# Vision-transformer block with eight experts: the expert layers issued in runs of four instead of runs of two

## What was changed

The order becomes four first layers and then four second layers, the first layers being four experts ahead. The first layers rotate over three pairs of PSUM banks, the second layers over two banks. `gelu` has eight buffers instead of four. To make room in SBUF, three tiles of the attention stage join the pixel tiles in the region that the expert stage reuses.

```diff
         x2 = [sb(f"x2_{p}", [P, T]) for p in range(2)]
-        gelu = [sb(f"gelu{b}", [P, 2, T]) for b in range(4)]
         wb = [sb(f"wb{p}", [P, E, T]) for p in range(2)]
+        gelu = [sb(f"gelu{e}", [P, 2, T]) for e in range(E)]
...
-        z1_banks = [psum[:, 0:2, :], psum[:, 2:4, :]]
-        y_bank = banks[4:8]
+        GROUP = E // 2
+        z1_banks = [psum[:, 0:2, :], psum[:, 2:4, :], psum[:, 4:6, :]]
+        y_bank = banks[6:8]
...
                 def first_layer(u, p, e):
                     if e == 0:
                         pe.wait_ge(x2_ready, u + 1)
-                    wait(pe, gelu_ready, E * u + e - 1)
+                    wait(pe, gelu_ready, E * u + (e - 2 if e > 2 else min(e, 1) - 1))
...
                 def second_layer(u, p, e):
                     pe.wait_ge(gelu_ready, E * u + e + 1)
-                    wait(pe, weighted_ready, E * u + e - 3)
+                    wait(pe, weighted_ready, E * u + e - 1)
                     for half in range(2):
-                        last = nc.tensor.matmul(y_bank[e % 4][D * half:D * half + D, 0:T], w2_sb[:, e, :],
-                                                gelu[e % 4][:, half, :], start=True, stop=True)
+                        last = nc.tensor.matmul(y_bank[e % 2][D * half:D * half + D, 0:T], w2_sb[:, e, :],
+                                                gelu[e][:, half, :], start=True, stop=True)
                     last.then_inc(y_done, 1)
 
                 def quad(u, p, has_next, _):
-                    for e in range(0, E, 2):
-                        for d in range(2):
-                            if e + 2 < E:
-                                first_layer(u, p, e + 2 + d)
+                    for e in range(0, E, GROUP):
+                        for d in range(GROUP):
+                            if e + GROUP < E:
+                                first_layer(u, p, e + GROUP + d)
                             elif has_next:
                                 first_layer(u + 1, 1 - p, d)
-                        for d in range(2):
+                        for d in range(GROUP):
                             second_layer(u, p, e + d)
...
                 def gelus(u, p, e):
                     act.wait_ge(z1_done, E * u + e + 1)
-                    wait(act, y_done, E * u + e - 3)
-                    nc.scalar.activation(gelu[e % 4][:, :, :], z1_banks[e % 2][:, :, 0:T], ACT.Gelu,
+                    wait(act, y_done, E * u + e - 7)
+                    nc.scalar.activation(gelu[e][:, :, :], z1_banks[e % 3][:, :, 0:T], ACT.Gelu,
                                          bias=b1_full[:, e:e + 1]).then_inc(gelu_ready, 1)
```

More of the change, by code:

```diff
@@ L105, in vit_block_program @@
         z = [sb(f"z{p}", [P, T]) for p in range(2)]
-        xnT = [sb(f"xnT{p}", [C, 2, 2, P]) for p in range(2)]
-        probs = [sb(f"probs{b}", [C, 2, N]) for b in range(2)]
-        probsT = [sb(f"probsT{b}", [C, 2, N]) for b in range(2)]
         nmax = sb("nmax", [C, 4, 2])
@@ L195, in steps, with sb_early @@
                 step(t, t % 2, stages(t))
-        with ExitStack() as pixels:
-            xt = [pixels.enter_context(nc.sbuf_tensor(f"xt{p}", [P, KC, 2, 2 * PATCHES], f32)) for p in range(2)]
+        with ExitStack() as early:
+            def sb_early(name, shape):
+                return early.enter_context(nc.sbuf_tensor(name, shape, f32))
+            xt = [sb_early(f"xt{p}", [P, KC, 2, 2 * PATCHES]) for p in range(2)]
+            xnT = [sb_early(f"xnT{p}", [C, 2, 2, P]) for p in range(2)]
+            probs = [sb_early(f"probs{b}", [C, 2, N]) for b in range(2)]
+            probsT = [sb_early(f"probsT{b}", [C, 2, N]) for b in range(2)]
         x2 = [sb(f"x2_{p}", [P, T]) for p in range(2)]
-        gelu = [sb(f"gelu{b}", [P, 2, T]) for b in range(4)]
         wb = [sb(f"wb{p}", [P, E, T]) for p in range(2)]
+        gelu = [sb(f"gelu{e}", [P, 2, T]) for e in range(E)]
         weighted = [sb(f"weighted{b}", [P, T]) for b in range(2)]
         result = [sb(f"result{p}", [P, T]) for p in range(2)]
-        z1_banks = [psum[:, 0:2, :], psum[:, 2:4, :]]
-        y_bank = banks[4:8]
+        GROUP = E // 2
+        z1_banks = [psum[:, 0:2, :], psum[:, 2:4, :], psum[:, 4:6, :]]
+        y_bank = banks[6:8]
         x2_ready = sem("x2_ready")
@@ L471, in first_layer @@
                         pe.wait_ge(x2_ready, u + 1)
-                    wait(pe, gelu_ready, E * u + e - 1)
+                    wait(pe, gelu_ready, E * u + (e - 2 if e > 2 else min(e, 1) - 1))
                     for half in range(2):
                         a, b = D * half, D * half + D
-                        last = nc.tensor.matmul(z1_banks[e % 2][:, half, 0:T], w1_gamma[a:b, e, :], x2[p][a:b, :],
+                        last = nc.tensor.matmul(z1_banks[e % 3][:, half, 0:T], w1_gamma[a:b, e, :], x2[p][a:b, :],
                                                 start=True, stop=True)
@@ L503, in _ @@
                 pe.wait_ge(expert_weights_loaded, 16 * 3)
-                first_layer(0, 0, 0)
-                first_layer(0, 0, 1)
+                for e in range(GROUP):
+                    first_layer(0, 0, e)
                 quads(pe, quad)
@@ L602, in quad @@
                     for e in range(E):
-                        if e + 2 < E:
-                            gelus(u, p, e + 2)
+                        if e + GROUP < E:
+                            gelus(u, p, e + GROUP)
                         elif has_next:
-                            gelus(u + 1, 1 - p, e + 2 - E)
+                            gelus(u + 1, 1 - p, e + GROUP - E)
                 steps(act, step)
                 act.preload_act_table_set("gelu_and_others")
-                gelus(0, 0, 0)
-                gelus(0, 0, 1)
+                for e in range(GROUP):
+                    gelus(0, 0, e)
                 quads(act, quad)
@@ L865, in weigh_expert @@
                     wait(dve, sum_ready, E * u + e - 1)
-                    nc.vector.scalar_tensor_tensor(weighted[e % 2][:, :], y_bank[e % 4][:, 0:T], b2_sb[:, e:e + 1],
+                    nc.vector.scalar_tensor_tensor(weighted[e % 2][:, :], y_bank[e % 2][:, 0:T], b2_sb[:, e:e + 1],
                                                    wb[p][:, e, :], ALU.add, ALU.mult)\
```

## The program it belongs to

```python
def _L0_ffn_ref(x, gamma, beta, Wr, br, W1, b1, W2, b2):
    ...
    xn = (x - mu) * jax.lax.rsqrt(var + EPS) * gamma + beta
    logits = jnp.einsum('bsd,de->bse', xn, Wr) + br
    top_vals, top_idx = jax.lax.top_k(logits, K)
    w = jax.nn.softmax(top_vals, axis=-1)
    w_full = jnp.einsum('bsk,bske->bse', w, jax.nn.one_hot(top_idx, E, dtype=w.dtype))
    y = jnp.zeros(x.shape[:-1] + (DOUT,), x.dtype)
    for e in range(E):
        h = jax.nn.gelu(jnp.einsum('bsd,dh->bsh', xn, W1[e]) + b1[e], approximate=False)
        y_e = jnp.einsum('bsh,hd->bsd', h, W2[e]) + b2[e]
        y = y + y_e * w_full[..., e, None]
    return y
```

## Where the time went without the edit

| what | value |
|---|---|
| time, median of 3 runs | 874.62 us |
| the profiled execution's own time | 872.72 us |
| its span (first to last instruction) | 870.2 us |
| mean granted TensorE clock | 0.973 of full speed |
| TensorE busy, whole span | 825.2 us (95%) |
| VectorE busy | 696.1 us (80%) |
| ScalarE busy | 514.7 us (59%) |
| from 600 to 700 us: TensorE / VectorE / ScalarE busy | 100.00 / 73.44 / 58.02 us, clock 1.00 |

### One profiled run, no edit

How to read it: one execution, slowest core, us unless ns; L and a number is a source line. 1 busy time by engine, 2 the same in 40 slices (tenths; PEclk the granted TensorE clock), 3 DMA queues, 4 the chain that set the end, 5 groups by cost and what they waited for, 6 DMA issues and landing times.

```text
span 870.2 us, 18392 instructions
## 1 busy us (share of the span) xinstructions
PE 825.2 (95%) x5014; PEld 399.8 (46%) x5014; DVE 696.1 (80%) x1812; ACT 514.7 (59%) x1186; POOL 148.6 (17%) x260
## 2 busy tenths in 40 slices
PE   4999999999999999999986699999999999999997
PEld 2455555555555555555552233333334333433342
DVE  1589999999999999999983577777777777777776
ACT  1376676766766667667654355555555555555553
POOL 0123323233233332332321000000000000000000
PEclk9899999999999999999976799999999999999999
DMA  9445455364453544635000866776667766677662
GB/s 358 172 196 221 137 205 196 142 224 157 179 220 129 211 178 158 224 137 200 1 4 21 178 145 146 167 157 146 143 144 162 161 145 148 143 154 167 153 142 58
DMA packets 28541, 137.64 MB, mean 158 GB/s; under 512 B 15456, under 2 KB 19808, under 8 KB 20448
## 3 DMA queue, kind: packets, MB, share of 16 engines
q1 hardware_dynamic: 28512, 137.29, 54.5%
HBM read 130.00 MB, written 7.26 MB: 158 GB/s over the span
## 4 chain that ended last, share of the span: by engine, by line
PE 77%; DVE 12%; issue 6%; DMA 2%; SPq 1%; ACT 1%; DVEq 1%; POOL 0%; ACTq 0%
PE psum L475 22%; PE psum L483 21%; PE psum L321 12%; PE psum L371 7%; PE psum L385 3%; PE psum L359 3%; DVE nmax L682 3%; PE psum L429 3%; PE psum L406 2%; DVE sq_lo L766 1%; DVE xnT L831 1%; SPq L262 1%; DMA wb<-w_rows 1%; DVE is_max L713 1%; PE psum L418 1%
## 5 line engine op out<-in xcount | busy, mean ns | idle before, releaser
L598 ACT ACTIVATE gelu<-psum,b_full 128x788 f32<-128x788 f32 x256 | 221.2, 914 | 171.9 <-PE psum L475 171.8
L866 DVE SCALAR_TENSOR_TENSOR weighted<-psum,b_sb,wb 128x394 f32<-128x394 f32 x256 | 160.7, 628 | 114.8 <-PE psum L483 85.0
L475 PE MATMUL psum<-x,w_gamma 64*128 64x394 f32 x1024 | 207.1, 523 | 2.8 <-ACT gelu L598 2.5
L483 PE MATMUL psum<-gelu,w_sb 128*64 128x394 f32 x1024 | 200.0, 512 | 7.3 <-DVE weighted L866 7.3
L321 PE MATMUL psum<-xt,tok_w_sb 128*64 128x392 f32 x768 | 154.9, 514 | 7.3 <-DMA xt<-x_in 7.3
L475 PEld LDWEIGHTS psum<-x,w_gamma 64*128 64x128 f32 x1024 | 89.0, 188 | 118.7 <-ACT gelu L598 79.2
L882 DVE TENSOR_TENSOR result<-weighted,result 128x394 f32<-128x394 f32 x224 | 125.4, 560 | 0.1
L483 PEld LDWEIGHTS psum<-gelu,w_sb 128*64 128x64 f32 x1024 | 62.8, 137 | 128.4 <-issue 96.4
L524 ACT ACTIVATE probs<-psum,nmax 99x197 f32<-99x197 f32 x256 | 109.4, 435 | 15.4 <-DVE nmax L682 11.8
L907 POOL TENSOR_TENSOR probs<-probs,rsums 99x394 f32<-99x394 f32 x64 | 54.8, 856 | 209.8 <-DVE rsums L687 209.8
L938 POOL COPY x<-xn_store 128x394 f32 (+1 forms) x32 | 16.5, 517 | 352.7 <-PE psum L475 352.7
(11 more groups left out here) (92 smaller groups left out, 920.4 us busy)
## 6 DMA issues: line engine op xcount, KB each, us to landing
xt<-x_in SPq DMA_DIRECT2D x31, 2352.0 KB, 8.6
wb<-w_rows SPq DMA_DIRECT2D x64, 788.0 KB, 9.0
tokens_out<-result SPq DMA_DIRECT2D x32, 197.0 KB, 8.0
w_rows<-w_turned SPq DMA_DIRECT2D x192, 4.0 KB, 5.4
xt<-x_in SPq DMA_DIRECT2D x3, 784.0 KB, 7.0
h_store<-w_in SPq DMA_DIRECT2D x1, 512.0 KB, 6.4
w_rows<-w_turned SPq DMA_DIRECT2D x32, 0.2 KB, 3.8
w_rows<-w_turned SPq DMA_DIRECT2D x32, 0.4 KB, 3.7
```

The source lines that it names most:

```text
L475: last = nc.tensor.matmul(z1_banks[e % 2][:, half, 0:T], w1_gamma[a:b, e, :], x2[p][a:b, :], start=True, stop=True)
L483: last = nc.tensor.matmul(y_bank[e % 4][D * half:D * half + D, 0:T], w2_sb[:, e, :], gelu[e % 4][:, half, :], start=True, stop=True)
L598: nc.scalar.activation(gelu[e % 4][:, :, :], z1_banks[e % 2][:, :, 0:T], ACT.Gelu, bias=b1_full[:, e:e + 1]).then_inc(gelu_ready, 1)
L866: nc.vector.scalar_tensor_tensor(weighted[e % 2][:, :], y_bank[e % 4][:, 0:T], b2_sb[:, e:e + 1], wb[p][:, e, :], ALU.add, ALU.mult)\
```

## Timing with the edit

Change in run time: +5.1%.

The kernel after takes 919.42 us, the median of 4 runs (916.27 to 922.03), against 873.83 us for the kernel before on the same occasions (4 runs, 872.95 to 876.72): a ratio of 1.0514, 95% interval 1.0463 to 1.0565. It is 5.1% slower. The four runs of the kernel after fall into two pairs, 916.3 and 916.9 us at a mean granted clock of 0.975 and 922.0 us twice at 0.963, so the median lies between them. The profiled execution took 916.9 us; it has a span of 915.1 us and a mean granted clock of 0.975 (before: 870.2 us and 0.973).

The account below looks back on a forecast made before the run. TensorE was taken to bound the expert stage. Four experts were to take 6.65 us (second layers 3.7, first layers 2.95) against 6.00, 64 times, 42 us more, with the attention stage unchanged: 916 us, range 896 to 932.

Parts of the forecast that it names:

- The saving at the turns: Between first and second layers on TensorE: half of the turns go, 0.35 us less for four experts, 64 times, 22 us.
- The wait of the third and fourth second layer: Second layers' run: third starts at 1.7 us instead of 1.32, fourth at 2.9 instead of 1.98, end at about 3.7.
- The first layers: Run of four first layers: 2.64 + 0.20 us and some 0.1 us for the fourth, awaiting the first Gelu's banks: 2.95 us.
- The strongest way to the other side: VectorE frees the two banks early enough that TensorE never stops; turns saved give about 853 us; faster by over 0.5%: 0.08.

## Afterwards

### Why the prediction was right

The prediction was 916 us in a range of 896 to 932, against 919.42 measured. Its mechanism is the one that the runs show. That the round of four experts came out within 0.01 us (6.65 forecast, 6.66 measured) is in part luck: two small errors in it cancel, as told below.

**Main cause.** With two PSUM banks for a run of four second layers, the third and the fourth wait until VectorE has weighed the first and the second. Four experts take 6.66 us instead of 6.00, and 64 such rounds make 42 of the 44 us by which the expert stage grew. With the order of two and two put back alone, and all banks and buffers left as changed, the kernel took 877.1 us (ratio to before 1.0013, interval 0.9983 to 1.0043). With the one addition that VectorE did between its first and second weighing moved to the end of the run before, and nothing else, it took 886.4 us. With VectorE's work cut to 48 of 394 columns as well, so that four second layers ran through in 2.82 us, the kernel with runs of four took 859.9 us (0.982 of before).

**The saving at the turns.** The prediction took 0.15 and 0.20 us for the two turns from one layer to the other, read off as what 1.47 and 1.53 us hold beyond four pairs of instructions at 0.33 us, and 0.35 us saved in a round. Four second layers that never wait took 2.80 to 2.82 us where two runs of two took 2.94, and four first layers 2.85 to 2.90 instead of 3.06: 0.12 to 0.14 and 0.16 to 0.21 us. At their upper ends the two make the 0.35 of the forecast. The round of 5.71 us, with VectorE's work cut to 48 columns, gives 0.29 together, since its first layers took 2.89 us with a small wait for the first Gelu in them. The term was right; a kernel with all its waits for VectorE gone gets 16 us of its 22. The Trainium skill, on the page "TensorEngine Tiling (Array Packing)", section "Tiling Modes", says that a change of tiling mode drains TensorE, not a mere change of tile. First layers here use 64 rows by 128 columns of the array and second layers 128 rows by 64 columns; the traces agree with a price at each change of mode, and give it as 0.12 to 0.21 us. No run tells a drain from another cost that the turn may have.

**The wait of the third and fourth second layer.** Forecast were starts at 1.7 and 2.9 us after the start of the run, and its end at 3.7. The trace has 1.70, 2.91 and 3.72 for the runs of experts 4 to 7. The 0.15 us that the prediction put between the end of a weighing and the next layer's start, as an estimate for which no row of before stood, measured 0.14 and 0.15. In the runs of experts 0 to 3 everything is 0.08 or 0.09 us later: the first weighing begins 1.01 us after the run's start instead of 0.93, and the run takes 3.81. The program makes VectorE wait for one more semaphore there, that of the router's weights; that this is the reason was not tested. The average is 3.77 us, 0.07 more than forecast.

**The first layers.** Forecast 2.95 us with 0.1 us of waiting for the first Gelu, measured 2.89 or 2.90 in the stretch from 690 to 735 us and 2.85 near the stage's start (from 498 us). The wait is about half of what was forecast: the fourth first layer's weights were loaded 2.03 us after the run's start, against 1.98 by a step of 0.66 us, and 1.95 us after it where the first layers took 2.85. The forecast had some 0.05 us too much here and 0.07 too little for the second layers, which nearly cancel in the round.

**What was left out.** The sum gave 42 us more; between the two profiled executions there are 44.9. The expert stage grew by 44.2 us, 2 more than 64 rounds give. At its start TensorE waits for the router's weights. With four banks it had done four second layers by then, with two banks only two, so 1.3 us of work (two times 0.66) moved behind the wait; this was read from the rows and not tested alone, and the rest of the 2 us was not traced. The last 0.7 us arose ahead of the stage and can't be put down to the change: over the kernels profiled here the stage began anywhere from 464.4 to 471.0 us. The forecast was 3.4 us below the median, and 0.9 below the profiled execution of 916.9.

**The strongest way to the other side** was that VectorE would free the banks early enough and 853 us would come out. With VectorE's work cut to 48 columns 859.9 us were measured, so this was the correct price of the saving, roughly (22 us forecast, 16 measured). The condition wasn't met: a weighing of 0.63 us, an addition of 0.56 and another weighing of 0.63 come in a row, behind two second layers of 0.66 us each.

### What to carry to other kernels

A run of matmuls longer than its number of PSUM banks can go at the pace of the engine that empties them from the first reused bank on, even if that engine is idle for a third of the stage; an engine fast enough within the run avoids it (with 48 columns to weigh, the same two banks sufficed). Before grouping work to save turns, lay the consumer's instructions, pending ones included, beside the producer's within one run: here 0.3 us of saving a round stood against nearly 1 us of waiting. And look at both sides of a split: with the banks divided the other way the same wait came back behind ScalarE's Gelu (905.6 us).

### What the runs showed of the hardware

- VectorE's weighing took 0.63 us over 394 columns, 0.42 over 197 and 0.27 over 48: half the columns are two thirds of the time. Worked out from the first two, each column costs about 1.07 ns and each instruction about 0.21 us besides; for 48 columns this gives 0.26. So shortening it frees a bank later than the column count suggests, which fits that the kernel with 197 columns still waited and took 875.8 us where 853 to 862 had been expected.
- TensorE can be shown busy for 99.6% of a stretch and still wait: in the runs of four with 197 columns the rows of the second layers' matmuls shown above have no gap, and the 0.3 us (3.11 instead of 2.80 us) are seen only in the weight loads, each 0.12 us behind the end of a weighing.
- The granted clock stayed at 1.00 in the windows from 500 us on (the level of 2.4 GHz), with TensorE busy for 92% in the kernel after as with 100% before, so none of the loss there is the clock's.
